# A LoRA linear layer by seven block products: first-phase traffic spread over its tiles, read-out order, unit products ahead, last tile by banks

**Trace summary.** The page is one execution under the profiler, slowest core; times in us unless marked ns, Lnnn a source line. Parts: engine busy times, 40 slices in busy tenths (PEclk is TensorE's granted clock), DMA queues, the critical chain, the costliest instruction groups (busy, mean ns, idle before and its releaser), DMA issues.

```text
span 1347.5 us, 18275 instructions
## 1 busy us (share of the span) xinstructions
PE 1317.5 (98%) x7136; PEld 1208.9 (90%) x7136; DVE 594.5 (44%) x831; ACT 223.4 (17%) x408; POOL 191.9 (14%) x98
## 2 busy tenths in 40 slices
PE   7999979999999999999999999999999999999998
PEld 7999879999998888899999999999988888888886
DVE  4244345444545444564343645434644345533321
ACT  4111122111122000121111212111311111201110
POOL 0000012222220000022444522122100000000000
PEclk9999989999999999999999999999999999999999
DMA  5347767777688777746668755675566778855552
GB/s 199 130 151 264 235 240 283 265 257 255 237 274 287 249 253 266 295 161 239 240 240 301 268 202 151 196 217 194 177 231 237 252 257 299 291 188 196 197 193 102
DMA packets 93513, 308.78 MB, mean 229 GB/s; under 512 B 10482, under 2 KB 19746, under 8 KB 93474
## 3 DMA queue, kind: packets, MB, share of 16 engines
q1 hardware_dynamic: 93474, 308.35, 66.8%
HBM read 211.82 MB, written 97.01 MB: 229 GB/s over the span
## 4 chain that ended last, share of the span: by engine, by line
PE 87%; DMA 5%; DVE 4%; SPq 2%; ACT 1%; issue 1%; POOL 0%; DVEq 0%; ACTq 0%
PE acc L915 31%; PE acc L928 28%; PE acc L921 26%; PE acc L962 2%; DMA pool<-xT 2%; SPq L395 1%; DMA pool<-wT 1%; DVE h_keep L745 1%; DVE h_cols L751 1%; DMA w_sums<-pool 1%; DMA w_raw<-w_sums 1%; SPq L457 1%; POOL pool L854 0%; PE turned L951 0%; ACT x_hi L580 0%
## 5 line engine op out<-in xcount | busy, mean ns | idle before, releaser
L928 PE MATMUL acc<-w_lo,x_hi 128*128 128x352 f32 (+2 forms) x2304 | 566.0, 344 | 0.0
L928 PEld LDWEIGHTS acc<-w_lo,x_hi 128*128 128x128 f32 x2304 | 404.2, 189 | 33.2
L915 PE MATMUL acc<-w_hi,x_hi 128*128 128x352 f32 x1536 | 336.3, 327 | 19.9 <-DVE keep L780 11.7
L915 PE MATMUL acc<-w_hi,x_lo 128*128 128x352 f32 x1536 | 332.2, 324 | 0.0
L915 PEld LDWEIGHTS acc<-w_hi,x_hi 128*128 128x128 f32 x1536 | 258.9, 190 | 20.7 <-issue 12.4
L915 PEld LDWEIGHTS acc<-w_hi,x_lo 128*128 128x128 f32 x1536 | 264.6, 189 | 0.0
L921 PE MATMUL acc<-w_hi,x_hi 128*128 128x512 f32 x768 | 242.0, 396 | 0.1
L686 DVE TENSOR_TENSOR x_lo<-pool,x_hi 128x1024 fp32r<-128x1024 f32 x110 | 142.2, 1293 | 220.9 <-ACT x_hi L580 220.7
L921 PE MATMUL acc<-w_hi,x_lo 128*128 128x512 f32 x768 | 239.6, 392 | 0.0
L580 ACT ACTIVATE x_hi<-pool 128x1024 fp32r<-128x1024 f32 x110 | 116.2, 1056 | 706.8 <-PE acc L928 398.6
L786 DVE TENSOR_TENSOR pool<-acc,pool 128x352 f32<-128x352 f32 (+2 forms) x176 | 102.5, 635 | 184.6 <-PE acc L962 182.0
(11 more groups left out here) (35 smaller groups left out, 413.4 us busy)
## 6 DMA issues: line engine op xcount, KB each, us to landing
pool<-xT SPq DMA_DIRECT2D x142, 512.0 KB, 6.0
pool<-x SPq DMA_DIRECT2D x64, 512.0 KB, 5.7
out<-pool SPq DMA_DIRECT2D x48, 512.0 KB, 2.8
pool<-wT SPq DMA_DIRECT2D x32, 512.0 KB, 7.0
w_sums<-pool SPq DMA_DIRECT2D x32, 512.0 KB, 3.6
w_raw<-w_sums SPq DMA_DIRECT2D x32, 512.0 KB, 5.6
s_sums<-pool SPq DMA_DIRECT2D x32, 512.0 KB, 8.2
pool<-s_sums SPq DMA_DIRECT2D x32, 512.0 KB, 5.6
```

The costliest lines, as they stand in the source:

```text
L915: mm = nc.tensor.matmul(acc[j][:, o, 0:COLS_A], xs, w_hi[:, s, base + o * COLS_A:base + (o + 1) * COLS_A], start=(k == 0 and part == 0), s ...
L928: mm = nc.tensor.matmul(acc[j][:, o, low:low + n], x_hi[:, j, k], w_lo[:, slot(ph, k), first:first + n], start=False, stop=end and (ph not ...
```

**Timings so far.**

- median of 3 runs: 1349.38 us (1348.33 to 1349.4)
- the profiled execution's own time: 1349.27 us
- its span: 1347.5 us
- mean granted clock of TensorE: 0.994 of full
- busy: TensorE, VectorE, ScalarE, GpSimd: 1317.5, 594.5, 223.4, 191.9 us
- DMA: 308.78 MB, mean 229 GB/s

**Task.**

```python
result = einsum('bsd,od->bso', x, base_weight) + base_bias      # 2048 x 2048 weights
A, Bw = lora_A_w[adapter_ids], lora_B_w[adapter_ids]            # per sequence
h = einsum('bsd,brd->bsr', x, A)
out = x + result + einsum('bsr,bor->bso', h, Bw)
```

**Modification.**

- The A columns in a slot are put in the order low, high for j = 0 and high, low for j = 1, so that the low ones are at the outer edge. The x_lo products in the bank with h leave out the 16 low columns. So the product of x_lo with the low part of A, which the kernel before added to h, is not computed.
- Preparation begins at place 2 instead of 4.
- The pieces of P1 are loaded in tiles 1, 3, 6, 9, 12 and split and stored in the tile after each. Those of P4 stay in tiles 2 to 9.
- The next phase's first four weight chunks are loaded one each in SP's steps 11 to 14, behind `load_x` and `load_out`.
- DVE's step begins with `read_out` where the tile before is of a phase without low-rank products (P1, P6, P5).
- Ahead of its first chunk TensorE waits for the unit matrix and multiplies it 24 times with itself, into `turned`.
- The last tile of P3 turns its own h after chunk 5 and adds its low-rank products after chunk 6. Its last chunk is done bank by bank, DVE reads each bank out as it ends, and SP stores each half.

```diff
-A_AT = (0, AC + HALF)
+HI_AT = (RANK, AC + HALF)
+LO_AT = (0, AC + HALF + RANK)
...
-PREP_FROM = 4
+PREP_FROM = 2
...
+WARM = 24
...
+PIECE_LOAD = {(P1, 1): 0, (P1, 3): 1, (P1, 6): 2, (P1, 9): 3, (P1, 12): 4,
+              (P4, 2): 5, (P4, 4): 6, (P4, 6): 7, (P4, 8): 8}
+PIECE_SPLIT = {(ph, t + 1): n for (ph, t), n in PIECE_LOAD.items()}
...
+LAST = Tile(P3, PAIRS - 1, 1)
+LAST_TURN, LAST_LORA = 5, 6
...
+            def store_last():
+                b = OUT_AT[P3][1][0]
+                for o in range(2):
+                    at = slice(o * BANK, (o + 1) * BANK)
+                    sp.wait_ge(acc_read, place(LAST) + o + 1)
+                    sp.dma_start(out[row(LAST):row(LAST) + 1, :, HALF + o * BANK:HALF + (o + 1) * BANK],
+                                 pool[:, b, at]).then_inc(pool_out[b], DMA)
...
                 load_out(tile)
+                early = row(tile) - (2 * PEELED - 1)
+                if ph + 1 < len(PHASES) and 0 <= early < AHEAD:
+                    load_w_first(ph + 1, early)
...
-                if j == 0 and piece_at(tile) is not None:
-                    load_piece(piece_at(tile))
+                if (ph, row(tile)) in PIECE_LOAD:
+                    load_piece(PIECE_LOAD[ph, row(tile)])
...
+                if place(tile) and back.ph not in LORA_PHASES:
+                    read_out(back)
                 if place(tile) and back.ph in H_ENDS:
...
-                if place(tile):
+                if place(tile) and back.ph in LORA_PHASES:
                     read_out(back)
...
-            read_out(Tile(P3, PAIRS - 1, 1))
+            b = OUT_AT[P3][1][0]
+            dve.wait_ge(pool_in[b], DMA * (LOADS[P3][b] + PAIRS))
+            for o in range(2):
+                rows = pool[:, b, o * BANK:(o + 1) * BANK]
+                dve.wait_ge(last_done, o + 1)
+                nc.vector.tensor_tensor(rows, acc[1][:, o], rows, ALU.add).then_inc(acc_read, 1)
...
+                        ends = part == 1 and o == H_BANK[j]
+                        low, high = (0, COLS_A)
+                        if ends:
+                            low, high = (RANK, COLS_A) if j == 0 else (0, COLS_A - RANK)
+                        mm = nc.tensor.matmul(acc[j][:, o, low:high], xs,
+                                              w_hi[:, s, base + o * COLS_A + low:base + o * COLS_A + high],
+                                              start=(k == 0 and part == 0), stop=(k == KC - 1 and ends))
...
+            def last():
+                back = after(LAST, -1)
+                begin(LAST)
+                for k in range(KC - 1):
+                    chunk(LAST, k)
...
+                    if k == LAST_TURN:
+                        turn(LAST)
+                    if k == LAST_LORA:
+                        low_rank(LAST)
+                j, k = LAST.j, KC - 1
...
+                for o in range(2):
+                    at = slice(o * BANK, (o + 1) * BANK)
+                    hi = w_hi[:, s, AC + o * BANK:AC + (o + 1) * BANK]
+                    nc.tensor.matmul(acc[j][:, o], x_hi[:, j, k], hi, start=False, stop=False)
+                    nc.tensor.matmul(acc[j][:, o], x_lo[:, j, k], hi, start=False, stop=False)
+                    nc.tensor.matmul(acc[j][:, o], x_hi[:, j, k], w_lo[:, s, at], start=False,
+                                     stop=True).then_inc(last_done, 1)
+
+            pe.wait_ge(eye_filled, 3)
+            for _ in range(WARM):
+                nc.tensor.matmul(turned[:, 0:P], eye[:], eye[:], start=True, stop=True)
```

More of the change, by code:

```diff
@@ L457, in load_w, with load_w_first @@
                 sp.dma_start(w_raw[:, slot(ph, k)], what).then_inc(w_in[slot(ph, k)], DMA)
[L459 to L467, removed]
+            def load_w_first(ph, k):
+                if k == 0:
+                    if ph == P6:
+                        for b in PREP_AT:
+                            sp.wait_ge(pool_out[b], DMA * STORES[P2][b])
+                    if ph >= 2:
+                        sp.wait_ge(summed, TILES * (ph - 1))
+                load_w(ph, k)
             def load_w_rest(ph):
@@ L525, in step @@
                     prep_store_last(chunk)
-                if j == 1 and piece_at(tile) is not None:
-                    store_piece(piece_at(tile))
+                if (ph, row(tile)) in PIECE_SPLIT:
+                    store_piece(PIECE_SPLIT[ph, row(tile)])
                 if tile == Tile(P1, 3, 0):
@@ L554, in _ @@
                     step(Tile(ph, 0, 1))
-                for i in range(1, PEELED):
+                for i in range(1, PAIRS):
                     for j in range(2):
                         step(Tile(ph, i, j))
[L558 to L563, removed]
+            store_last()
             sp.wait_ge(keep_out, DMA * TILES)
             for b in range(BUFFERS):
-                if STORES[-1][b]:
-                    sp.wait_ge(pool_out[b], DMA * STORES[-1][b])
+                stored = STORES[-1][b] + (b == OUT_AT[P3][1][0])
+                if stored:
+                    sp.wait_ge(pool_out[b], DMA * stored)
         @block.scalar
@@ L648, in step @@
                     h_high(tile)
-                if j == 1 and piece_at(tile) is not None:
-                    piece_high(piece_at(tile))
+                if (ph, row(tile)) in PIECE_SPLIT:
+                    piece_high(PIECE_SPLIT[ph, row(tile)])
                 if i >= PEELED and ph + 1 < len(PHASES):
@@ L813, in step @@
                     h_low(tile)
-                if j == 1 and piece_at(tile) is not None:
-                    piece_low(piece_at(tile))
+                if (ph, row(tile)) in PIECE_SPLIT:
+                    piece_low(PIECE_SPLIT[ph, row(tile)])
                 if i >= PEELED and ph + 1 < len(PHASES):
@@ L962, in low_rank @@
                     mm = nc.tensor.matmul(acc[j][:, o, low:low + m], h_stack[:], b_stack[:, j, first:first + m],
-                                          start=False, stop=True,
+                                          start=False, stop=tile is not LAST,
                                           skip_group_check=ph == P7 or (ph in H_PHASES and o == H_BANK[j]))
@@ L982, in whole @@
                         low_rank(back)
+            def last():
[3 more added lines that the diff above has]
+                    chunk(LAST, k)
+                    if k == TURN_AFTER:
+                        turn(back)
+                    if k == LORA_AFTER:
+                        low_rank(back)
+                    if k == LAST_TURN:
[3 more added lines that the diff above has]
+                j, k = LAST.j, KC - 1
+                s = slot(P3, k)
+                pe.wait_ge(w_lo_done, KC * P3 + KC)
+                for o in range(2):
[8 more added lines that the diff above has]
+                nc.tensor.matmul(turned[:, 0:P], eye[:], eye[:], start=True, stop=True)
             for j, k in FIRST_CHUNKS:
@@ L995, in _ @@
                         whole(Tile(ph, 0, j))
-                with pe.Fori(1, PAIRS) as i:
+                with pe.Fori(1, PAIRS - (ph == P3)) as i:
                     for j in range(2):
                         whole(Tile(ph, i, j))
-            turn(Tile(P3, PAIRS - 1, 1))
-            low_rank(Tile(P3, PAIRS - 1, 1))
+            whole(Tile(P3, PAIRS - 1, 0))
+            last()
 def kernel(x, itok_B_6_15, L0_cond_base_weight, L0_cond_base_bias, L0_cond_lora_A_w, L0_cond_lora_B_w):
```

12 lines of the change are left out of this document (5 added, 7 removed).

**Effect.** Change in run time: -1.4%.

The changed kernel takes 1329.57 us (median of 4 runs, 1329.43 to 1331.51) against 1348.86 of the kernel before beside it: ratio 0.9863, 95% interval 0.9846 to 0.9880. The forecast was 1327.7, the range 1322.5 to 1336. The profiled execution took 1329.43, its span 1327.7, so 19.8 us less than the span before where the sum had 21.6.

A forecast was written before the change was run, and what follows sets the result against it. TensorE, busy 1317.5 of 1347.5 us, was taken to bound the kernel; savings of 16.2 (P1), 3.4 (columns) and 2.0 (last tile) sum to 21.6, from 1349.27 to 1327.7 us, range 1322.5 to 1336.

The forecast's parts named there:

- P1's stall, -16.2: P1: two TensorE gaps and the half rate after them, caused by late x loads, vanish; -16.2 us, bounds -16.2 and 0.
- I still take no stall: P1: x loads keep a 4.1 us margin; drift of 2.0 a round, 6.0 over three rounds, taken to cause no stall.
- rival D: P1: SP falls behind a whole step each round; round 36.5 us, 42.8 with weight loads; 1356.8 us; chance 0.05.
- case A: A stall stays in P1, by drift or x of P2's first tiles behind preparation; 1332.7 or 1338.9 us; chance 0.2.
- Read-out first, costed with the traffic: DVE's step in P1: read-out ahead of x_lo delays x_lo 1.5 us, takes the copy off TensorE's path; within the joint -16.2.
- Hidden by a tile: Single weight loads for P2: at most 1.6 us each on SP, hidden because ACT asks a tile after issue; otherwise up to 6.3.
- P6 and P5 at 0: P6 and P5: the new read-out order costs nothing; P6's sums hidden by 0.8 us at 11.13 a tile.
- P2's preparation at 0, bounds -4.7 and +4.7: P2: preparation shifts two tiles, POOL's difference still in every third tile; h_cols waits unchanged, 0, bounds -4.7 and +4.7.
- Columns, -3.4: x_lo products in four phases: 512 products, each 6.7 ns shorter for 16 fewer columns; -3.4 us, bounds 0 and -6.7.
- Unit products at 0: Kernel start: 24 products end about 4.5 us, 3.7 idle follow, no earlier full rate; 0, bounds -2.5 and +0.8.
- Rival B: Kernel start: the unit products bring the full clock rate sooner; 1325.2 us; chance 0.1.
- Last tile, -2.0: End of P3: DVE ends at 1342.7 instead of 1344.2, half-size store saves 0.5; -2.0 us, bounds -1.5 and -2.6.

The follow-up runs named there:

- bundled: The changed kernel with the next phase's four weight loads issued together after step 11 again, in every phase; 1327.55 us.

**Why the prediction was right, point by point.**

- **P1's stall, -16.2:** measured -16.2, and the cause named was the right one, x late in SP's queue. But the step "I still take no stall" was right by 2.1 us only, and in part by luck. Its margin of 4.1 was too small: x of tile 7 was to go at T(5) + 5.2 = 72.9 and went at 69.26, 17.8 after the stores at 51.47 and not 21.5, so the margin was 7.6. The reason that it gave for this held: from the stores to the last load it took 4.6 to 6.0 us in P1's four rounds and not 8.5. Its drift was too small as well: 2.0 a round with the worst steps, none as likely, and measured for the loads 2.0, 2.6 and 3.5, for x 5.5 in all, more than the 4.1. The round was the 36.5 of rival D, but from other parts: the first had 22.9 from stores to next loads where D had 25.7, and 13.5 from there to the stores where it had 10.8. The late queue then cost 2.0 us in P2's first tile: like case A of the rivals, in small, and next to where it named it ("x of P2's first tiles behind preparation"), but by the weights of chunks 4 to 7, which the sum did not count, and not by x.
- **Read-out first, costed with the traffic:** right. It has a worth of its own where x is late: 3.5 us beside the old traffic, and a gap of 2.4 with the old order.
- **Which part carries it:** the text treated the three traffic edits as one. The runs show them as alternatives; the pieces' new tiles suffice, and single weight loads beside the rest cost time. "Hidden by a tile" was true of their data and not of their place in the queue.
- **P6 and P5 at 0:** right, 11.13 us a tile as before, no wait.
- **P2's preparation at 0, bounds -4.7 and +4.7:** tiles 1 to 15 of P2 got 2.0 us shorter, 0.6 of it columns, the other 1.4 collisions. That is within the bounds, and less than the spread from 1.4 to 8.0 over the profiles above, so it may be chance.
- **Columns, -3.4:** mis-sized, -2.6. The step from a mean duration of 13 ns less to 6.7 ns for every product failed: a duration is not a pace, and even tiles gained nothing.
- **Unit products at 0:** right for another reason. The step "107 ns each at 1.2 GHz" failed: 24 took 5.38 us, 0.22 each, so that idle time behind them was 0.8 us and not 3.7; and still the first groups ran at half rate. Real work began at half rate behind the narrow products (1.02 us a group) and at full rate behind the wide ones (0.56). The Trainium skill, TensorE: Matmul & The Clock Gate, section "What's actually happening", says that activity releases the throttled state; the wide products agree with that, and the narrow ones did not do it here. Rival B was thus possible, though not with this edit.
- **Last tile, -2.0:** mis-sized, -1.1. DVE's part was 1.2 of 1.5; the 0.5 off the store did not come, and the end is 4.5 us after the last product's start and not 3.9.
- **P4's last tile, +1.4:** not in the sum, and there in four of the thirteen profiles (changed, old order, old pieces, early preparation alone). VectorE and GpSimd in order of time, before, changed, and bundled (VectorE's row of each first):

```profile
956.04 1.22 DVE L733 TENSOR_TENSOR pool<-pool 128x1024 f32<-128x1024 f32 x1
...
956.04 3.48 POOL L869 TENSOR_TENSOR keep<-pool,keep 128x1024 f32<-128x1024 f32 x1 [8.88 <-DMA pool<-x]
```

```profile
935.91 3.44 DVE L750 TENSOR_TENSOR pool<-pool 128x1024 f32<-128x1024 f32 x1
...
935.86 2.41 POOL L893 TENSOR_TENSOR keep<-pool,keep 128x1024 f32<-128x1024 f32 x1 [9.12 <-DMA pool<-x]
```

```profile
933.20 1.22 DVE L753 TENSOR_TENSOR pool<-pool 128x1024 f32<-128x1024 f32 x1
...
933.21 3.48 POOL L896 TENSOR_TENSOR keep<-pool,keep 128x1024 f32<-128x1024 f32 x1 [8.89 <-DMA pool<-x]
```

Whichever began first kept its 1.22 or 2.41 us, and the other took 1.1 or 2.2 longer (before, the two starts agree to 0.01 us, and it was VectorE that kept its time). Where POOL was 50 ns ahead, DVE's sum came 2.2 us late, ACT made `x_hi` from it ahead of `h_stack`, and TensorE waited. The Trainium skill, SBUF — State Buffer, section "SBUF: two separate sides", calls the port pair that the two share an exclusive lock that the first to start holds for its whole instruction; these rows agree.

The total was 1.9 us over the forecast: +2.0 and +1.4 for the two new waits, +0.9 for the tail, +0.8 for the columns, less 3.4 that P2, P4 and the first tiles gave by timing. So the total fell within the range partly because errors on both sides met.

**What to carry to other kernels.**

In a queue that one engine issues in order, cost a round by what stands between a wait for another engine and the next load that the critical engine needs, and compare the round with the time that it has: two microseconds a round over it are invisible until the margin is gone. When several edits spread the same traffic, undo them one at a time, since each may be enough and one may be a loss. Unit products ahead of this kernel brought nothing at 128 columns and full rate at 512, so look at the first real group before believing in them. Where VectorE's short operations are on TensorE's path, letting GpSimd wait for them is worth a try: P2 lost 0.9 and 1.3 us with the wait and 1.4 to 8.0 without, in single profiles.

**What the runs showed that was not expected.**

Ahead of the first group, products of 128 columns, each with its own weight load, follow one another at 0.22 us (24 in 5.38 us), those of 512 columns at 0.44 (14 in 6.21); in the last chunk, at full rate, products of 512 columns follow at 0.23. Behind the former the real work began at half rate, behind the latter at full rate. Sixteen columns less in one of nine products shorten a chunk by 10 ns in odd tiles and by nothing in even ones, which differ in the bank, and so in the place within a group, where the shorter product stands; why was not tried. Two stores of 256 KB end as long after VectorE (3.4 us) as one of 512 KB did (3.3).
